# Seven first products, then seven gate products, at the start of each mixture chunk

## What was changed

At the start of a chunk TensorE issues the first products of blocks 0 to 6, then the gate products of blocks 0 to 6, and from block 7 on goes as before (the first product of b, then the gate product of b - 1, none at b = 7). The wait for the turned weights stands between the two groups. The four spreading products at blocks 2, 14, 26 and 38 are moved to 8, 20, 32 and 44, and what ScalarE and VectorE do with them moves along; two transposing pieces on TensorE move from 8 and 13 to 9 and 14. No instruction is added or taken out.

```diff
--- before.py
+++ after.py
@@ -419,6 +419,7 @@
         h1_p = (b_bank[:, 0, 0, :], b_bank[:, 0, 1, :], k_bank[:, :])
         gate_p = (b_bank[:, 1, 0, :], b_bank[:, 1, 1, :])
         RING, GRING = len(h1_p), len(gate_p)
+        LEAD = 7
         W1_PARTS = 2 * SP
         HW1 = NW1 // 2
 
@@ -429,8 +430,8 @@
             return b_bank[:, u % 2, :, :].rearrange("p b t -> p (b t)")
 
 
-        Z_AT = (66, 78, 90, 102, 2, 14, 26, 38)
-        PE_XT, PE_XFT, PE_ZT, PE_SCORE = (8, 13), (48, 53), 58, 126
+        Z_AT = (66, 78, 90, 102, 8, 20, 32, 44)
+        PE_XT, PE_XFT, PE_ZT, PE_SCORE = (9, 14), (48, 53), 58, 126
         ACT_XT, ACT_RSTD, ACT_XFT, ACT_ZT = (10, 15), 40, (50, 55), 60
         DVE_MEAN, DVE_VAR = 30, 37
 
@@ -1685,12 +1686,15 @@
                 pe.wait_ge(z_built, c.count(SP, 4))
                 if not first:
                     pe.wait_ge(o_ready, c.count(1, 0))
-                for b in range(BLKS + 1):
+                for b in range(LEAD):
+                    hidden(c, b)
+                pe.wait_ge(wt_kept, c.count(TILES, TILES))
+                for b in range(LEAD):
+                    gate(c, b)
+                for b in range(LEAD, BLKS + 1):
                     if b < BLKS:
                         hidden(c, b)
-                    if b == 1:
-                        pe.wait_ge(wt_kept, c.count(TILES, TILES))
-                    if b >= 1:
+                    if b > LEAD:
                         gate(c, b - 1)
                     k = z_at(b, 0)
                     if k is not None and (k >= 4 or not last):
```

## What the kernel has to compute

```python
z = jnp.einsum('nd,sdr->nsr', xf, P)             # 4096 tokens, 8 subspaces of 16
scores = jnp.einsum('nsr,smr->nsm', z, C)        # 64 experts in each subspace
topv, topi = jax.lax.top_k(scores, K)            # K = 4
w = jax.nn.softmax(topv, axis=-1)
...
h = jax.nn.gelu(jnp.einsum('nsr,nskrh->nskh', z, W1g) + b1g)
yl = jnp.einsum('nskh,nskhr->nskr', h, W2g) + b2g
comb = jnp.einsum('nskr,nsk->nsr', yl, w)
comb = comb.reshape(xf.shape[0], S * R)
out = jax.nn.gelu(comb @ G1 + g1b) @ G2 + g2b
```

## The kernel as it stood

| what | us |
|---|---|
| median of 3 runs | 12485.12 |
| lowest, highest | 12480.58, 12491.51 |
| profiled execution, its own time | 12468.17 |
| its span in the trace | 12466.4 |
| TensorE busy over the span | 11136.9 (89%) |
| VectorE busy | 10316.1 (83%) |
| ScalarE busy | 9708.9 (78%) |

### One profiled run, no edit

One profiled execution on the slowest core, in us unless ns is written; L12 is line 12 of the kernel. 1 busy time (PEld: TensorE's weight loads), 2 busy tenths in 40 slices (PEclk: granted clock), 3 DMA queues, 4 the chain that ended last, 5 costly groups with the idle time before them and its releaser, 6 DMA issues.

```text
span 12466.4 us, 203948 instructions
## 1 busy us (share of the span) xinstructions
PE 11136.9 (89%) x64280; PEld 6780.3 (54%) x64368; DVE 10316.1 (83%) x8503; ACT 9708.9 (78%) x20518; POOL 9757.0 (78%) x4959
## 2 busy tenths in 40 slices
PE   4999999999999999999999999999999999978777
PEld 2555555555555555555555555555555555542222
DVE  6888888888888888888888888888888888877777
ACT  5878878878878878878788878788888878856666
POOL 5888888888888888888888888888888888861110
PEclk8999999999999999999999999999999999988898
DMA  2111111111111111111111111111111111110000
GB/s 63 50 50 56 53 48 58 49 50 58 47 54 55 48 53 58 45 56 55 46 57 55 47 54 58 44 58 56 48 53 58 46 52 59 44 39 16 16 15 16
DMA packets 591687, 605.92 MB, mean 49 GB/s; under 512 B 47729, under 2 KB 580898, under 8 KB 590242
## 3 DMA queue, kind: packets, MB, share of 16 engines
q1 hardware_dynamic: 587554, 585.62, 14.6%
q0 software_dynamic: 3072, 6.30, 0.3%
HBM read 568.73 MB, written 10.49 MB: 46 GB/s over the span
## 4 chain that ended last, share of the span: by engine, by line
POOL 39%; PE 22%; issue 22%; DVE 13%; ACT 1%; POOLq 1%; DVEq 0%; DMA 0%; ACTq 0%; SPq 0%
POOL state L605 31%; DVE state L1142 6%; PE b_bank L1472 5%; PE y_bank L1485 4%; POOL exp_t L630 3%; POOL xn_rs L596 2%; PE b_bank L1669 2%; POOL dt_w L619 2%; PE y_bank L1650 2%; PE c_bank L1517 2%; DVE u_buf L1105 2%; POOL gated L612 1%; PE k_bank L1425 1%; PE f_bank L1417 1%; DVE u_buf L1113 1%
## 5 line engine op out<-in xcount | busy, mean ns | idle before, releaser
L605 POOL TENSOR_TENSOR state<-state,c_bc 128x1024 f32<-128x1024 f32 x3072 | 7640.6, 2491 | 1396.3 <-DVE state L1142 1378.9
L1142 DVE TENSOR_TENSOR_SCAN state<-decay,b_bank 128x1024 f32<-128x1024 f32 x3072 | 6991.3, 2279 | 1694.8 <-PE b_bank L1472 1643.9
L848 ACT ACTIVATE decay<-dt_w,ea 128x508 f32<-128x508 f32 x6144 | 4025.5, 708 | 228.8 <-DVE state L1142 194.6
L1472 PE MATMUL b_bank<-d_b,dtu_t 64*128 64x256 f32 x24576 | 3552.6, 408 | 388.2 <-DVE state L1142 159.7
L1485 PEld LDWEIGHTS y_bank<-ident,state 128*128 128x128 f32 x24576 | 2836.1, 143 | 1255.8 <-issue 1118.1
L1485 PE MATMUL y_bank<-ident,state 128*128 128x128 f32 x24576 | 3311.1, 278 | 8.9 <-POOL state L605 7.9
L1472 PEld LDWEIGHTS b_bank<-d_b,dtu_t 64*128 64x128 f32 x24576 | 2158.7, 189 | 1088.9 <-issue 668.9
L861 ACT ACTIVATE d_b<-id,bt 128x64 f32<-128x64 f32 x8192 | 2055.1, 335 | 0.0
L1417 PE MATMUL f_bank<-xn_rs,win 96*128 96x512 f32 x1536 | 895.4, 712 | 143.7 <-POOL xn_rs L596 138.7
L1351 DVE TENSOR_TENSOR d_b<-d_b,b_bank 128x512 f32<-128x512 f32 x1024 | 666.4, 685 | 223.6 <-PE b_bank L1669 194.5
L789 ACT ACTIVATE exp_t<-u_buf 128x512 f32<-128x512 f32 x384 | 239.4, 623 | 637.4 <-DVE u_buf L1105 637.4
(11 more groups left out here) (223 smaller groups left out, 11352.8 us busy)
## 6 DMA issues: line engine op xcount, KB each, us to landing
c_bc<-c_scratch SPq DMA_DIRECT2D x1024, 512.0 KB, 3.7
win<-in_w_in_dram SPq DMA_DIRECT2D x16, 576.8 KB, 4.3
c_scratch<-bct SPq DMA_DIRECT2D x512, 8.0 KB, 1.5
wbk<-in_w_back_dram SPq DMA_DIRECT2D x16, 288.0 KB, 4.0
xn_rs<-dt_w SPq DMA_DIRECT2D x32, 128.0 KB, 2.3
xn_rs<-state SPq DMA_DIRECT2D x32, 128.0 KB, 2.3
xn_rs<-win SPq DMA_DIRECT2D x32, 128.0 KB, 2.3
h_scratch<-c_bc SPq DMA_DIRECT2D x4, 768.0 KB, 3.5
```

Source lines behind the costliest of these rows:

```text
L605: pool.tensor_tensor(s_j, s_j, c_bc[:, QN * q:QN * q + QN, 2 * S * pr:2 * S * (pr + 1)].rearrange("p n (b t) -> p b n t", b=2), ALU.mult). ...
L848: act.activation(decay[:, grp % 3, :, n, 1:S], nd[:, :, 1:S], ACT.Exp, scale=ea[:, a:a + 1]).then_inc(decay_full, 1)
L1142: dve.tensor_tensor_scan(state[:, j % RS, :, :, :].rearrange("p a n t -> p (a n t)"), decay[:, j // 2 % 3, 2 * pr:2 * pr + 2, :, :].rearra ...
L1472: ins = pe.matmul(out_v, dtu_t[rows, i, 2 * pr + h, :], d_b[rows, pr, h, QN * q:QN * q + QN, :], start=True, stop=True)
```

## Expected

TensorE's instruction order and clock were taken to set the pace. An earlier first sum and the moved spreading product net about 0; 0.5 us clock loss over eight chunks adds 4 us to 12485: 12489 us, range 12470 to 12508.

## Timing with the edit

The edit hardly moved the run time (+0.37%).

| what | before | after |
|---|---|---|
| median, us (10 runs each) | 12484.68 | 12524.20 |
| lowest to highest, us | 12449.61 to 12497.51 | 12510.94 to 12532.63 |
| ratio to before, 95% interval | | 1.0037 (1.0026 to 1.0047) |
| span of the profiled execution, us | 12466.4 | 12528.0 |
| start of the first chunk's Gelus, us from the span's start | 11222.98 | 11239.88 |

The kernel became 0.37% slower, 39.5 us by the medians. A loop is counted here from the load of ScalarE's table ahead of a chunk's first Gelu to ScalarE's copy of the finished output bank. All eight loops got longer, by 4.1 to 7.8 us each, 44.4 us together.

The account below looks back on a forecast made before the run.

Parts of the forecast that it names:

- The step that failed: Behind block 8: the moved spreading product costs 0.7 to 0.9 us at full clock, cancelling the 0.7 us gain; net about 0.
- The clock: Chunk start: a later rise makes the first sum nearly twice as long, 1 to 2 us lost per chunk; counted 0.5.
- The head's timing: Chunk start: first gate product about 1 us later, seven multiplications end near 11550.8, first sum 0.7 us earlier.
- The rival, 2 us gained per chunk: Chunk start: clock rises no later, ScalarE and VectorE stay a block ahead; 12469 us, no chance of its own given.

## Looking back

### Why the prediction was wrong

The measured time, 12524.2 us, is 35 us above the forecast of 12489 and outside its range of 12470 to 12508; slower by over 0.2% had been given a chance of 0.10. The loss has two causes of about the same size. First, the shift of the spreading products by six blocks put what VectorE does with them into the wrong place of a group of four blocks: with the shift alone the kernel took 12503.0 us beside 12475.5 for the kernel before, ratio 1.0025 (1.0015 to 1.0035). Second, with the lead (seven first products, then seven gate products) TensorE's clock rises later at each chunk's start: with the lead alone it took 12496.6 us beside 12475.5, ratio 1.0020 (1.0011 to 1.0030), and with the lead alone and eight products added that nobody reads but that bring the clock up, 12478.7 beside 12475.6, ratio 1.0001 (0.9991 to 1.0010).

**The step that failed: "The spreading product ... now comes after block 8 ... that takes the gain back. The net is about 0."** It priced the moved work by TensorE's product alone, 0.7 to 0.9 us, and once. But four products moved, and each takes along two VectorE operations of 0.74 us, three and seven blocks later. Before, these stood behind the multiplication of the second block of a group of four (blocks 5 and 9 for the product at 2), when TensorE was about to make its sum of four blocks and asked VectorE for no bank; VectorE would soon have waited for the gate product behind that sum, so the piece was free. Shifted by six they stand behind that of the last block (11 and 15), the first multiplication after the sum. The next multiplication comes later by the piece, and the gate product that needs its bank waited 0.65 us in the step read. The stretch from the third chunk's second to its 14th sum grew from 46.70 to 49.43 us in the changed kernel, and to the same 49.43 with the shift alone. With TensorE's order kept and VectorE's pieces moved by two blocks (and ScalarE's second copy, which had to go along), that stretch fell to 45.86 us, while the stretch behind it, whose pieces this moved from the good place to the bad one, rose from 63.60 to 66.40. The prediction did not look at any stretch behind the first sum. Over the eight chunks the stretches from the second to the 14th sum grew by 27.4 us that it did not have, 2.7 us in each middle chunk, 6.3 in the first and 4.7 in the last.

**The clock: the right mechanism, sized too small.** The prediction named it ("a later rise would make the first sum ... nearly twice as long: a loss of 1 to 2 us per chunk") but counted it with 0.5. The granted clock rose 11.4 to 14.3 us after ScalarE's table load ahead of the chunk's first Gelu, instead of 6.3 to 8.2. In the third chunk the products that prepare the first sum took 1.96 us instead of 1.08, and the head (from the table load to the second sum) 15.37 instead of 13.85. Over the eight chunks the heads grew by 1.3 to 3.1 us each, 17.1 us together. With the lead alone, where one spreading product too runs at half the clock in the head, it was 3.2 us in the third chunk. In the fifth chunk of that same execution the clock happened to rise early, 8.6 us after the table load, and the head took 14.81 us there instead of 16.4 to 17.4. In the third chunk of the changed kernel the granted clock was 0.50 while TensorE was busy 3.50 of 6.00 us; it rose 1.8 to 4.8 us after the first sum had begun, over the eight chunks. The Trainium skill, "TensorE: Matmul & The Clock Gate", section "What's actually happening", says that the default is the throttled state and that activity releases it. The trace agrees: 0.50, which is 1.2 GHz, through the broken work of the lead, and 1.00, which is 2.4 GHz, after the unbroken work of the sum. That rule alone would have favoured the late rise over the early one.

**The head's timing was nearly right.** The first gate product was forecast 1 us later; it came 4.2 us after the table load against 3.0. The seven multiplications were forecast to end 9.3 us after it and ended at 10.0, against 11.0 before. The first sum was forecast 0.7 us earlier and came 0.1 later; in the lead with the clock up by the added products it was 0.7 earlier (8.69 us after the table load against 9.43).

**The rival, 2 us gained per chunk, did not happen.** It asked for a clock that rises no later and for ScalarE and VectorE a block ahead of TensorE. The first was met only with the eight added products, and the gain was 0.7 us. The second was not: a bank for the next first product is free only after a Gelu, and TensorE issues that product only behind the seven gate products, so ScalarE idled 4.20 us in the third chunk of the changed kernel while VectorE worked.

The parts: 17.1 us of heads and 27.4 us of middle stretches are, up to rounding, the 44.4 us by which the eight loops over 128 blocks grew; the medians grew by 39.5. The two causes add up: the shift alone makes the loops longer by 20.9 us, the lead alone by 22.8, 43.7 together.

### What to carry to other kernels

When a piece of work is moved in a software pipeline, every engine's share of it moves: find the repeating group (here four blocks and their sum), and look for each share at its place within the group, before and after. A VectorE operation of 0.74 us was free in the slot where TensorE was at its sum and VectorE would have idled; two slots away a gate product waited 0.65 us for it. Batching products so that they wait for other engines one at a time may cost TensorE its clock, and the bill comes in the next dense stretch, here the first sum.

### What the runs showed of the hardware

With the lead alone, eight products whose result nobody reads made the eight loops shorter by 28 us (1017.6 to 989.8): with the granted clock at 1.00 the products behind them took 0.39 us instead of 0.61 each. The same eight products in the changed kernel raised the clock too, but it fell back 3 to 7 us later in every chunk; in the third one TensorE was busy 3.24 of 4.00 us in the stretch of the fall. In the kernel with the lead alone, which has one spreading product more there, the clock held in seven of the eight chunks, in the third one through a stretch with only 2.52 of 4.00 us busy, and fell back for some 3 us in the seventh. What tells these apart was not settled; a busy share read from the trace does not, since at half the clock the same product counts for longer.
